# Ten weight slots in place of four, late output products and a first expert by token tile, in a two-layer gated cross-attention kernel

## The diff under test

- The ring grows to ten slots. Slots 4 to 9 lie in the storage of the values of heads 0 to 11 (V012), two for each four heads; each is used when the products with these values are done (pv_mm). Order and place of the loads are set by tables (SLOT, FIRST_LOADS, SECOND_LOADS, EXPERT_LOADS). Up to head 9 the loads stay where they were; after that there is one in each of the heads 10 to 15, where it was one in head 11, two in head 14 and one in head 15. The lo parts of the first two w2 tiles move from VectorE to GpSimd.
- Products of token tile 1 are held back from head 6 on (HELD), no longer from head 8 on, and made up in heads 13 to 15 and at the end; the product (15, 0) comes second at the end, not third.
- Layer norm 3, the first expert's first product and the gate logits run by token tile: tile 0 whole, then tile 1. The identity products there are gone. VectorE computes the lo part of tile 0 ahead of the scaling of tile 1.
- The bias NB is computed by tensor_scalar with a scalar per partition, not by tensor_tensor.

```diff
-WARM_UP, KEEP_WARM = 7, (6, 5)
+WARM_UP = 7
...
-OUT_FIRST = {h: [(h - 1, t) for t in range(T)] for h in range(1, H)}
-for _h, _late in ((9, []), (10, []), (11, []), (12, []), (13, [(8, 1), (9, 1)]), (14, [(10, 1)]), (15, [(11, 1)])):
-    OUT_FIRST[_h] = [(_h - 1, 0)] + _late
-OUT_LAST = [(12, 1), (13, 1), (15, 0), (14, 1), (15, 1)]
+HELD = 6
+OUT_FIRST = {h: [(h - 1, 0)] + [(h - 1, 1)] * (h - 1 < HELD) for h in range(1, H)}
+OUT_FIRST[13] += [(6, 1), (7, 1)]
+OUT_FIRST[14] += [(8, 1)]
+OUT_FIRST[15] += [(9, 1), (10, 1)]
+OUT_LAST = [(11, 1), (15, 0), (12, 1), (13, 1), (14, 1), (15, 1)]
...
-FIRST_RELEASES = {h: [("Wq", h // 2 + 1)] for h in range(1, 12, 2)}
-SECOND_RELEASES = {h: [("Wo", h // 2 - 1)] for h in range(3, 10, 2)}
-FIRST_RELEASES[14] = [("Wo", 4), ("Wq", 7)]
-SECOND_RELEASES[15] = [("Wo", 5)]
+FIRST_LOADS = {1: [("Wo", 1)], 3: [("Wq", 4)], 5: [("Wq", 5)], 7: [("Wq", 6)], 9: [("Wq", 7)], 10: [("Wo", 6)], 11: [("Wo", 7)],
+               12: [("w1", 0)], 13: [("w1", 1)], 14: [("w2", 0)], 15: [("w1", 2)]}
+SECOND_LOADS = {3: [("Wo", 2)], 5: [("Wo", 3)], 7: [("Wo", 4)], 9: [("Wo", 5)]}
+EXPERT_LOADS = {g: [("w1", g + 3)] * (g < 7) + [("w2", g + 2)] for g in range(8)}
...
-LO_ON_VECTOR = [tile[0] in ("g", "d", "w2") or tile in (("V", 0), ("K", 1), ("K", 2), ("V", 2)) for tile in TILES]
+HOLD_AT = TILE_AT[("Wo", QUADS - 1)]
+BASE = [TILE_AT[tile] % RING for tile in (("Wo", 1), ("Wo", 2), ("Wq", 6), ("Wq", 5))]
+SLOT = [i % RING for i in range(HOLD_AT)]
+SLOT += [{("Wo", 3): 4, ("Wq", 6): BASE[2], ("Wo", 4): 5, ("Wq", 7): BASE[3], ("Wo", 5): 6, ("Wo", 6): 7, ("Wo", 7): BASE[0],
+          ("w1", 0): BASE[1], ("w1", 1): BASE[2], ("w2", 0): BASE[3], ("w1", 2): 8, ("w2", 1): 9}[tile]
+         for tile in TILES[HOLD_AT:TILE_AT[("w1", 3)]]]
+SLOT += [([4, 5, 6, 7] + BASE[:3] + [BASE[3], 8, 9])[n % 10] for n in range(len(TILES) - len(SLOT))]
+
+def before_in_slot(i):
+    return max((j for j in range(i) if SLOT[j] == SLOT[i]), default=None)
+
+LO_ON_VECTOR = [tile[0] in ("g", "d") or tile[0] == "w2" and tile[1] >= 2 or tile in (("V", 0), ("K", 1), ("K", 2), ("V", 2)) for tile in TILES]
...
+        def slot_parts(s):
+            if s < RING:
+                return W_hi[:, s, :], W_lo[:, s, :]
+            v = V012[:, (s - RING) // 2, (s - RING) % 2].rearrange("p c n -> p (c n)")
+            return v[:, 0:TILE], v[:, TILE:2 * TILE]
...
             act.wait_ge(raw_ld[slot], 16 * loads)
-            if i >= RING:
-                act.wait_ge(*tile_done(TILES[i - RING]))
-            nc.scalar.activation(W_hi[:, i % RING, :], RAW[:, slot, :], ACT.Copy).then_inc(w_hi, 1)
+            k = before_in_slot(i)
+            if k is not None:
+                act.wait_ge(*tile_done(TILES[k]))
+            elif SLOT[i] >= RING:
+                act.wait_ge(pv_mm, 4 * ((SLOT[i] - RING) // 2 + 1))
+            nc.scalar.activation(slot_parts(SLOT[i])[0], RAW[:, slot, :], ACT.Copy).then_inc(w_hi, 1)
...
-                    nc.vector.tensor_tensor(NB[:, t:t + 1], NMAX[:, t:t + 1], RQ[:, h // 2 % 2, h % 2, t:t + 1],
+                    nc.vector.tensor_scalar(NB[:, t:t + 1], NMAX[:, t:t + 1], RQ[:, h // 2 % 2, h % 2, t:t + 1], None,
                                             ALU.mult).then_inc(c_nb, 1)
...
-                for t in range(T):
-                    residual(t, wo_mm, wo_count(H - 1, t), 2, c_acc)
-                    if t:
-                        ln_scale(dve, 3, t - 1)
-                    dve.wait_ge(c_acc, t + 1)
-                    ln_stats(dve, 3, t)
-                ln_scale(dve, 3, T - 1)
-                for t in range(T):
-                    ln_lo_part(dve, 3, t)
-                lo_after(dve, nc.vector, ("Wo", PAIRS - 2))
+                residual(0, wo_mm, wo_count(H - 1, 0), 2, c_acc)
+                dve.wait_ge(c_acc, 1)
+                ln_stats(dve, 3, 0)
+                ln_scale(dve, 3, 0)
+                residual(1, wo_mm, wo_count(H - 1, 1), 2, c_acc)
+                dve.wait_ge(c_acc, 2)
+                ln_stats(dve, 3, 1)
+                ln_lo_part(dve, 3, 0)
+                ln_scale(dve, 3, 1)
+                ln_lo_part(dve, 3, 1)
...
+                def first_expert_in(t):
+                    wh, wl = parts(("w1", 0))
+                    rows = slice(t * P, (t + 1) * P)
+                    for i in range(IC):
+                        cols = slice(i * N + t * P, i * N + (t + 1) * P)
+                        for x, w_, done in ((XTh, wh, ln_hi), (XTh, wl, ln_hi), (XTl, wh, ln_lo)):
+                            pe.wait_ge(done, T * 3 + t + 1)
+                            for c in range(DC):
+                                w = slice(c * GCOLS + i * P, c * GCOLS + (i + 1) * P)
+                                last = nc.tensor.matmul(PS[:, E1_BANK[0], cols], w_[:, w], x[:, c, rows],
+                                                        start=c == 0 and x is XTh and w_ is wh, stop=c == DC - 1 and x is XTl)
+                        if t == T - 1:
+                            last.then_inc(e1_mm, 1)
...
-                for t in range(T):
-                    keep_warm(KEEP_WARM[t], Q_BANK)
-                    ln_transpose(pe, 3, t)
-
+                ln_transpose(pe, 3, 0)
+                wait_tile(pe, ("w1", 0))
+                first_expert_in(0)
                 pe.wait_ge(gate_lo, 1)
                 pe.wait_ge(c_acc, T)
-                for t in range(T):
-                    rows = slice(t * P, (t + 1) * P)
-                    pe.wait_ge(ln_lo, T * 3 + t + 1)
-                    for c in range(DC):
-                        last = three(nc, PS[0:E, GT_BANK, rows], GWh[:, c, :], GWl[:, c, :], XTh[:, c, rows], XTl[:, c, rows],
-                                     c == 0, c == DC - 1)
-                last.then_inc(lgt_mm, 1)
-                expert_in(0)
+                gate_logits(0)
+                ln_transpose(pe, 3, 1)
+                first_expert_in(1)
+                gate_logits(1).then_inc(lgt_mm, 1)
                 pe.wait_ge(lgt, 1)
```

More of the change, by code:

```diff
@@ L256, in raw_of @@
             return slot, (i + 2) // RAW_SLOTS + (slot > 0)
+        def slot_parts(s):
[3 more added lines that the diff above has]
+            return v[:, 0:TILE], v[:, TILE:2 * TILE]
         def parts(tile):
-            slot = TILE_AT[tile] % RING
-            return W_hi[:, slot, :], W_lo[:, slot, :]
+            return slot_parts(SLOT[TILE_AT[tile]])
         def wait_tile(pe, tile):
@@ L269, in tile_hi, with load_lo @@
             act.wait_ge(raw_ld[slot], 16 * loads)
-            if i >= RING:
-                act.wait_ge(*tile_done(TILES[i - RING]))
-            nc.scalar.activation(W_hi[:, i % RING, :], RAW[:, slot, :], ACT.Copy).then_inc(w_hi, 1)
+            k = before_in_slot(i)
[4 more added lines that the diff above has]
+            nc.scalar.activation(slot_parts(SLOT[i])[0], RAW[:, slot, :], ACT.Copy).then_inc(w_hi, 1)
         def tile_lo(eng, ops, i):
             eng.wait_ge(w_hi, i + 1)
-            ops.tensor_tensor(W_lo[:, i % RING, :], RAW[:, raw_of(i)[0], :], f32(W_hi[:, i % RING, :]),
-                              ALU.subtract).then_inc(w_lo[LO_ON_VECTOR[i]], 1)
+            hi, lo = slot_parts(SLOT[i])
+            ops.tensor_tensor(lo, RAW[:, raw_of(i)[0], :], f32(hi), ALU.subtract).then_inc(w_lo[LO_ON_VECTOR[i]], 1)
+        def load_lo(eng, ops, tile):
+            if LO_ON_VECTOR[TILE_AT[tile]] == (ops is nc.vector):
+                tile_lo(eng, ops, TILE_AT[tile])
         def lo_after(eng, ops, tile):
@@ L528, in _ @@
                         query_rms((h + 1) // 2)
-                    for tile in FIRST_RELEASES.get(h, []) + SECOND_RELEASES.get(h, []):
-                        tile_after(tile)
+                    for tile in FIRST_LOADS.get(h, []) + SECOND_LOADS.get(h, []):
+                        load_lo(pool, nc.gpsimd, tile)
+                load_lo(pool, nc.gpsimd, ("w2", 1))
                 ln_rsqrt(pool, 3)
[L532 to L537, removed]
+                for g in EXPERT_LOADS:
+                    for tile in EXPERT_LOADS[g]:
+                        load_lo(pool, nc.gpsimd, tile)
             @block.scalar
@@ L659, in _ @@
                         nc.scalar.activation(CP[:, 0, 512 * j:512 * (j + 1)], PS[:, T_BANK + j, :], ACT.Copy).then_inc(c_t_hi, 1)
-                    for tile in FIRST_RELEASES.get(h, []):
-                        tile_after(act, tile)
+                    for tile in FIRST_LOADS.get(h, []):
+                        tile_hi(act, TILE_AT[tile])
                     if h == 0:
@@ L671, in _ @@
                         copy_queries((h + QUERY_LEAD) // 2, 0)
-                    for tile in SECOND_RELEASES.get(h, []):
-                        tile_after(act, tile)
+                    for tile in SECOND_LOADS.get(h, []):
+                        tile_hi(act, TILE_AT[tile])
                     if h % 2 == 0 and h + 2 < H:
@@ L685, in _ @@
                 nc.scalar.activation(WARM[:, 0:1], ONE[:, 0:1], ACT.Gelu).then_inc(warm, 1)
```

(21 more changed lines are left out.)

## What the kernel has to compute

```python
x = x + jnp.tanh(g_xattn[0]) * _L0_xattn_ref(_layernorm(x), ctx_1024, ...)
x = x + jnp.tanh(g_ffn[0]) * _L0_ffn_ref(_layernorm(x), ...)          # SwiGLU, 512 -> 2048 -> 512
x = x + jnp.tanh(g_xattn[1]) * _L1_xattn_ref(_layernorm(x), ctx_1024, ...)
x = x + jnp.tanh(g_ffn[1]) * _L1_ffn_ref(_layernorm(x), ...)          # layer norm 3, then the experts

def _L1_xattn_ref(...):                 # 16 heads of 128, 512 keys
    q = rmsnorm((hidden_states @ Wq).reshape(B, Sq, H, D), gq)
    k = rmsnorm((ctx @ Wk).reshape(B, Skv, H, D), gk)
    v = (ctx @ Wv).reshape(B, Skv, H, D)
    attn = jax.nn.softmax(jnp.einsum('bqhd,bkhd->bhqk', q, k) / sqrt(D), axis=-1)
    return jnp.einsum('bhqk,bkhd->bqhd', attn, v).reshape(B, Sq, H * D) @ Wo

def _L1_ffn_ref(...):                   # 8 experts of 256, top 2, and a shared expert of 512
    logits = xf @ gate_w
    top_logits, top_idx = jax.lax.top_k(logits, 2)
    gates = jnp.sum(jax.nn.one_hot(top_idx, E) * jax.nn.softmax(top_logits)[..., None], axis=1)
    out_e = jnp.einsum('neh,ehd->ned', gelu(jnp.einsum('nd,edh->neh', xf, w1) + b1), w2) + b2
    return jnp.einsum('ne,ned->nd', gates, out_e) + gelu(xf @ shared_w1 + shared_b1) @ shared_w2 + shared_b2
```

## Baseline

| what | value |
|---|---|
| time, median of 3 runs (lowest to highest) | 348.41 us (347.81 to 349.05) |
| the profiled execution: span of its slowest core, of 342.1 to 346.4 us | 346.4 us |
| busy: TensorE, VectorE, ScalarE, GpSimd | 322.2, 258.5, 199.6, 154.8 us |
| chain that ended last: TensorE, VectorE, GpSimd, ScalarE, DMA | 59%, 20%, 8%, 4%, 4% |
| of it the product NB (line 859) | 4% |
| NB, 32 times: lowest, median, highest | 158, 161, 2354 ns |
| granted clock, 265 to 270 us and 270 to 275 us | 0.88, 0.78 |
| heads of attention: first NB, last NB | 160.1, 263.1 us |

### Profiler output for the unedited kernel

One profiled execution on the slowest core, in us unless ns is written; L12 is line 12 of the kernel. 1 busy time (PEld: TensorE's weight loads), 2 busy tenths in 40 slices (PEclk: granted clock), 3 DMA queues, 4 the chain that ended last, 5 costly groups with the idle time before them and its releaser, 6 DMA issues.

```text
span 346.4 us, 5581 instructions; the slowest of 8 cores (342.1 to 346.4 us)
## 1 busy us (share of the span) xinstructions
PE 322.2 (93%) x2007; PEld 283.4 (82%) x2007; DVE 258.5 (75%) x565; ACT 199.6 (58%) x337; POOL 154.8 (45%) x128
## 2 busy tenths in 40 slices
PE   6599999998998999897999999999996979999996
PEld 5488798887987988685789889888895879999994
DVE  2688774877776777987898888998988354965653
ACT  2375654754654655547746776667556527865640
POOL 1126773198099298463423343544215242443500
PEclk9789999999999999999999999999999899999999
DMA  7712415635525627142210312213102214475601
GB/s 164 231 61 49 135 62 181 184 72 172 191 72 165 186 70 233 62 146 80 80 62 0 123 55 68 70 55 121 62 0 61 76 54 136 162 225 152 231 3 61
DMA packets 11261, 37.89 MB, mean 109 GB/s; under 512 B 1497, under 2 KB 1753, under 8 KB 11234
## 3 DMA queue, kind: packets, MB, share of 16 engines
q1 hardware_dynamic: 11234, 37.54, 35.4%
HBM read 37.01 MB, written 0.52 MB: 108 GB/s over the span
## 4 chain that ended last, share of the span: by engine, by line
PE 59%; DVE 20%; POOL 8%; ACT 4%; issue 4%; DMA 4%; SPq 1%; ACTq 0%
PE PS L132 18%; PE PS L133 17%; PE PS L134 17%; DVE NB L859 4%; PE PS L1115 4%; DVE NMAX L853 3%; POOL RK L400 3%; DVE SQ L381 3%; DVE XN L868 3%; POOL WORK L403 2%; DMA RAW<-wkv 2%; DVE CTX_OR_PROBS L873 2%; PE PS L346 1%; DMA RAW<-wb 1%; ACT CTX_OR_PROBS L659 1%
## 5 line engine op out<-in xcount | busy, mean ns | idle before, releaser
L277 POOL TENSOR_TENSOR W_lo<-RAW,W_hi 128x1024 fp32r<-128x1024 f32 x38 | 94.1, 2478 | 90.2 <-ACT W_hi L272 90.2
L272 ACT ACTIVATE W_hi<-RAW 128x1024 fp32r<-128x1024 f32 x68 | 71.3, 1054 | 25.3 <-PE PS L134 11.0
L132 PE MATMUL PS<-XTh,W_hi 128*128 128x256 f32 x208 | 59.3, 285 | 0.2 <-POOL W_lo L277 0.2
L134 PE MATMUL PS<-XTh,W_lo 128*128 128x256 f32 x208 | 58.8, 283 | 0.0
L133 PE MATMUL PS<-XTl,W_hi 128*128 128x256 f32 x208 | 58.8, 283 | 0.0
L277 DVE TENSOR_TENSOR W_lo<-RAW,W_hi 128x1024 fp32r<-128x1024 f32 x30 | 41.5, 1387 | 13.1 <-ACT W_hi L272 12.7
L132 PEld LDWEIGHTS PS<-XTh,W_hi 128*128 128x128 f32 x208 | 39.8, 191 | 1.0 <-POOL W_lo L277 0.4
L133 PEld LDWEIGHTS PS<-XTl,W_hi 128*128 128x128 f32 x208 | 39.8, 192 | 0.6
L134 PEld LDWEIGHTS PS<-XTh,W_lo 128*128 128x128 f32 x208 | 39.8, 191 | 0.0
L624 ACT ACTIVATE XN<-PS,NB,RQ 128x512 f32<-128x512 f32 x32 | 24.8, 777 | 22.4 <-DVE NB L859 22.4
L132 PE MATMUL PS<-W_hi,KT 128*128 128x512 f32 (+1 forms) x74 | 29.6, 400 | 0.0
(11 more groups left out here) (161 smaller groups left out, 791.5 us busy)
## 6 DMA issues: line engine op xcount, KB each, us to landing
RAW<-wb SPq DMA_DIRECT2D x24, 512.0 KB, 4.0
RAW<-wd SPq DMA_DIRECT2D x20, 512.0 KB, 3.9
RAW<-wc SPq DMA_DIRECT2D x16, 512.0 KB, 3.6
RAW<-wkv SPq DMA_DIRECT2D x8, 512.0 KB, 5.1
RAW<-ctx_t SPq DMA_DIRECT2D x2, 256.0 KB, 4.9
X<-x SPq DMA_DIRECT2D x1, 512.0 KB, 7.9
RAW<-wa SPq DMA_DIRECT2D x1, 256.0 KB, 2.9
out<-X SPq DMA_DIRECT2D x1, 256.0 KB, 2.1
```

What stands on the lines that cost most here:

```text
L132: nc.tensor.matmul(out, a_hi, b_hi, start=first, stop=False)
L134: return nc.tensor.matmul(out, a_lo, b_hi, start=False, stop=last)
L272: nc.scalar.activation(W_hi[:, i % RING, :], RAW[:, slot, :], ACT.Copy).then_inc(w_hi, 1)
L277: ops.tensor_tensor(W_lo[:, i % RING, :], RAW[:, raw_of(i)[0], :], f32(W_hi[:, i % RING, :]), ALU.subtract).then_inc(w_lo[LO_ON_VECTOR[i]], 1)
```

## Measured

The kernel now needs 1.2% more time.

The changed kernel took 352.16 us (median; 351.17 to 355.49), the kernel before 348.40 us beside it: a ratio of 1.0118, 95% interval 1.008 to 1.0156. It became slower by 1.2%. The forecast was 342.5 us, with a range of 338.5 to 347.5. In a few executions, of the kernel before and of some variants, some cores of one die or of both ran at a much lower clock throughout; the ratios in this document leave those executions out, the medians do not.

What follows compares the result with a forecast made beforehand. In attention no single engine was taken to set the pace, but waits through VectorE's small steps; later experts were bound by TensorE. 2.5 + 1.5 + 1.8 + 1 - 1.5 + 1, about 6 us below 348.4, gave 342.5 us (338.5 to 347.5).

Steps and rivals of the forecast that it cites:

- NB as a scalar operation no longer waits for GpSimd: Attention heads: NB would behave like the reciprocal, freeing about 1.6 us each time, 0.7 us net as XN still waits.
- The heads gain 5.3 us: Sixteen heads of attention: gains of 2.5, 1.5, 1.8 and 1 us, less 1.5 us for added splits.
- 2.5 and 1.5 for NB: Attention pairs: about 0.5 us a pair over five pairs gives 2.5 us, and the slower first pair 1.5 us.
- 1.8 for the split saved in head 14: Head 14: two splits become one, so head 15 starts some 1.8 us earlier.
- 1 for the clock around it: Around head 14: the granted clock of 0.88 and 0.78 should return another 1 us.
- 1.5 for added splits: Heads 10, 12 and 13: added splits cost 0.5 us each, 1.5 us in all.
- The way into the experts gains 1 us: Residual to gate transposes, 11.5 us: first expert's first half fills the wait for the second token tile; 1 us gained.
- The later experts keep their pace: Experts after the first: bound by TensorE, so no change in their time was counted.
- The rival: Whole kernel: NB still waits, added splits cost 1.6 us each, half clock ahead of experts loses 3 us; 351 us; slower 0.11.

## Looking back

### Why the prediction was wrong

The forecast was 342.5 us and faster; the kernel took 352.2 us and was slower by 1.2%. The main cause is TensorE's granted clock between attention and the second expert: with the identity products gone and the first expert's product cut into narrow ones, it ran at 0.50 on all eight cores, for 6.8 to 20.5 us. The forecast's sum had put this at nothing. With identity products put back into the waits, and nothing else changed, the clock stayed at 1.00 there and the kernel took 346.7 us, 0.35% below the kernel before (0.1 to 0.6%). The half clock thus cost 5.5 us, more than the net gain of everything else.

- **NB as a scalar operation no longer waits for GpSimd.** Right: 32 times 0.21 us, where it had been 0.16 to 2.35 us. The normalisation XN behind it still waits for the split, as forecast: it took 1.08 us, and 0.49 us where it met none. (The 1.88 us that the forecast called its wait in the kernel before were its whole time.) The Trainium skill, page "SBUF — State Buffer", section "Who interferes with whom", says that a VectorE instruction with two SBUF inputs contends with a GpSimd instruction that reads SBUF, and that one with a single SBUF input outside the two-port modes does not. The trace agrees for NB in both forms.
- **The heads gain 5.3 us** (2.5 and 1.5 for NB, 1.8 for the split saved in head 14, 1 for the clock around it, less 1.5 for added splits). The sum came out near: they fell from 119.7 to 121.3 us to 115.9 us. Only the 4.0 us for NB were right for their reason: with NB alone changed in the kernel before, the quickest cores, at full clock, went from 119.7 to 115.5 us, and the kernel took 343.0 us. The other terms did not show as counted. At full clock the larger ring, the moved loads and the held products brought nothing more in the heads. The split saved in head 14 was not worth 1.8 us: from the last query norm to the last product with Wo it took 20.8 us with both splits and 20.8 to 20.9 us with one. What did differ is the clock: in the traced execution with NB alone five of eight cores had 3.4 us of half clock at the end of the heads and took 1.2 to 1.6 us longer, in that of the changed kernel none. That the sum fits is in part luck.
- **The way into the experts gains 1 us.** This step failed. From the last product with Wo to the first product with w2 it took 13.5 us before and 18.8 to 24.4 us after. With identity products put back, at full clock, it is 15.65 us, so the new order loses 2.1 us even then. 48 products of 128 columns take 0.11 us each, hardly less than the 0.12 us of 256 columns, which makes 5.3 us in place of 2.9 us, and GpSimd splits a weight tile just ahead of the norm's small steps: with that split put behind them, the cores at full clock took 14.6 us. The prediction named the risk of the narrow products and yet counted a gain. The remaining 3.1 to 8.8 us is the half clock.
- **The later experts keep their pace.** Only nearly right: 56.1 us before, 56.1 to 57.7 us after, and 57.7 to 58.4 us with identity products put back, where the half clock no longer hides the loss. There GpSimd's splits fall onto VectorE's ranking of the gate logits: one step takes 2.53 us in place of 0.29 us, and TensorE waits 1.4 us for an expert's lo part. It is the same kind of wait that had just been taken away from NB, in a new place. Whether the earlier loads or the lo parts moved to GpSimd brought it, no run separates.
- **The rival: half clock, 3 us, 351 us in all.** This was the way that it went, but priced too low and tied to the wrong condition. It was forecast along with NB still waiting for GpSimd and with added splits at 1.6 us each. Those did not happen; the clock alone was enough. The profile before showed a warning that was read as a cost only: at the end of attention its core had 3.4 us of half clock (the 0.88 and 0.78 of two neighbouring stretches).

Neither edit explains the loss by itself. With the first expert undivided, and the identity products still taken away, the kernel took 347.3 us: the clock fell on all cores too, but for 3.4 to 6.8 us, partly while TensorE waited. With the expert divided, the half clock lasted for up to 20.5 us. With GpSimd's split put behind the norm's steps, TensorE's first idle wait fell from 2.1 to 0.61 us and six cores of eight in the traced execution had no long half clock; the kernel still took 350.9 us, since the slowest core is the time.

What stays open: why the clock stayed low for 20.5 us on one core and came back after 6.8 us on another, and which core falls when the wait is short. Two cores of the same execution differ. On core 7 TensorE worked without an idle gap from 283.98 to 290.4 us, on narrow products and logits, at 0.50 throughout; the clock came back at 295.7 us, during products of 256 columns. On core 0 it came back at 280.1 us, after narrow products, logits and transposes and before any product of 256 columns. No run varied the width of the products alone, or the short waits between them, so which of the two prolongs the half clock is not shown. Nor did any run join the identity products with the split behind the norm's steps.

### What to carry to other kernels

Products that compute nothing but fill a wait of TensorE are part of the schedule: before they are taken out, read the granted clock of that stretch on every core, and price the work behind the wait at half speed. On several cores it is the slowest that counts: here a long half clock on two cores of eight cost most of what it cost on all of them (350.9 us, against 352.2 us and 346.7 us without it). And a small VectorE operation with two SBUF inputs beside GpSimd is worth a look by itself: here one line gave 1.4%, while the moved loads and splits met VectorE in a new place.

### What the runs showed that was not expected

- A product of 128 moved columns with 128 weight columns takes 0.11 us, one of 256 moved columns 0.12 us, and one of 128 moved columns with 8 weight columns 0.06 us: cutting the moved side from 256 to 128 columns nearly doubles the cost of the whole. At half clock both forms with 128 weight columns start every 0.21 us.
- With the split put behind the norm's steps, the same instructions with the same first wait of 0.61 us left the clock at 1.00 on one core (339.4 us) and took it to half for 17.1 us on another (347.8 us).
